# First block of a fused state-space kernel: order of loads, modulation and weight splits changed

## The diff under test

SyncE loads the shift and scale columns of the modulation weight (512 of 1536) ahead of x, and the other columns behind the small vectors. ScalarE's SiLU of c waits for c alone. The first block's modulate goes from GpSimd to VectorE. The splits, which stood in one run of 17 pairs ahead of the mean square, are placed in groups around the path: pair 0 ahead of the modulate, 1 to 5 around the mean square, 6 to 10 between the time-step input and the time steps, 11 and 12 behind the time steps, 13 to 16 at the end of step 0; ScalarE's heads follow the same order. The magnitudes of the gates and the scaling of the output weights move back as well (the latter to the ends of steps 0 and 1). TensorE projects the first two tiles of step 0 ahead of the transposes of the decays.

```diff
         # SyncE
-            sp.dma_start(cs_t[:, :, :], c_t).then_inc(s["mod_in_loaded"], 16)
-            sp.dma_start(wm.rearrange("p (k n) -> p k n", k=KH), w_mod.rearrange("(k p) n -> p k n", p=P)
-                         ).then_inc(s["mod_in_loaded"], 16)
+            sp.dma_start(cs_t[:, :, :], c_t).then_inc(s["c_loaded"], 16)
...
+            load_wm(slice(0, T), s["wm_loaded0"])
             sp.dma_start(xt[:, :, :], x[0:T, :].rearrange("(c p) n -> p c n", p=P)).then_inc(s["x_loaded"], 16)
...
+            load_wm(slice(T, MOD), s["wm_loaded1"])
         # GpSimd
             norm_power(0)
-            modulate(0, 0, 0)
-            modulate(0, 0, 1)
             rms_power(0)
         # ScalarE
-            act.wait_ge(s["mod_in_loaded"], 16 * 2)
+            act.wait_ge(s["c_loaded"], 16)
...
-            for n in range(WT // 2):
+            def head_weights(n):
...
+            for n in range(4):
+                head_weights(n)
             squares(0)
+            for n in range(4, 6):
+                head_weights(n)
             scale_h(0)
-
-            act.wait_ge(s["wo_loaded"], 16)
-            for t in range(YT):
-                act.activation(w_o[:, t, :], w_o[:, t, :], ACT.Copy, scale=mn_c[:, t:t + 1]).then_inc(s["wo_ready"], 1)
+            for n in range(6, 11):
+                head_weights(n)
...
             softplus_parts(0)
+            head_weights(11)
+            head_weights(12)
             decay_exp(0)
...
+                if first_run and k == 0:
+                    for n in range(13, WT // 2):
+                        head_weights(n)
+                    scale_wo(range(YT // 2))
+                if first_run and k == 1:
+                    scale_wo(range(YT // 2, YT))
         # VectorE
+            def first_modulate():
+                dve.wait_ge(s["xn_done"], 4)
+                dve.wait_ge(s["row_loaded"], 16)
+                dve.tensor_tensor(xt[:, :, :], xt[:, :, :], mod_row[:, 1:2, :].broadcast_to([P, NC, HID]), ALU.mult
+                                  ).then_inc(s["h_done"], 1)
+                dve.wait_ge(s["h_done"], 1)
+                dve.tensor_tensor(xt[:, :, :], xt[:, :, :], mod_row[:, 0:1, :].broadcast_to([P, NC, HID]), ALU.add
+                                  ).then_inc(s["h_done"], 1)
+
+            token_norm_a(0)
+            take_mod(0, mm)
+            dve.wait_ge(s["mod_fix"], 1)
+            add_one(1)
+            token_norm_b(0)
...
+            take_mod(1, misc)
+            take_mod(2, yp)
+            split_weights(0)
+            first_modulate()
+            for n in range(1, 4):
+                split_weights(n)
             token_ms(0)
+            split_weights(4)
+            split_weights(5)
...
             split_tokens(0, 0, 0)
             split_tokens(0, 0, 1)
+            rest_of_mod()
             time_step_input(0)
+            for n in range(6, 11):
+                split_weights(n)
             time_steps(0, 0)
+            split_weights(11)
+            split_weights(12)
...
                     if isinstance(b, int) and k == 1:
                         dve.wait_ge(s["inj_set"], NC)
+                        dve.wait_ge(s["w_ready"], WT)
...
+                if isinstance(b, int) and b == 0 and k == 0:
+                    for n in range(13, WT // 2):
+                        split_weights(n)
         # TensorE
             for n, bank in enumerate((mm, misc, yp)):
+                pe.wait_ge(s["wm_loaded1" if n else "wm_loaded0"], 16)
...
             project_dt(0, 0, KH)
+            for n in range(2):
+                project(pj[n], 0, 2 + n, 2 * KH).then_inc(s["pj_ready"], 1)
             transpose_decays(0)
...
-                if new:
+                if new and not (first_run and k == 0):
                     project_tile(0)
...
-                if new:
+                if new and not (first_run and k == 0):
                     project_tile(1)
```

More of the change, by code:

```diff
@@ L141, in mamba_phase @@
         s = {n: sem(n) for n in (
-            "const_set consts inj_set mod_in_loaded small_loaded c_silu w_head mod_sign mod_ready mod_fix mod_stored wo_loaded "
+            "const_set consts inj_set c_loaded wm_loaded0 wm_loaded1 small_loaded c_silu w_head mod_sign mod_ready mod_fix mod_stored wo_loaded "
             "w_ready wo_ready neg_a_ready "
@@ L204, in _, with load_wm @@
             sp.sem_inc(s["o_stored"], 16)
-            sp.dma_start(cs_t[:, :, :], c_t).then_inc(s["mod_in_loaded"], 16)
-            sp.dma_start(wm.rearrange("p (k n) -> p k n", k=KH), w_mod.rearrange("(k p) n -> p k n", p=P)
-                         ).then_inc(s["mod_in_loaded"], 16)
+            sp.dma_start(cs_t[:, :, :], c_t).then_inc(s["c_loaded"], 16)
+            def load_wm(cols, done):
+                sp.dma_start(wm.rearrange("p (k n) -> p k n", k=KH)[:, :, cols],
+                             w_mod.rearrange("(k p) n -> p k n", p=P)[:, :, cols]).then_inc(done, 16)
+            load_wm(slice(0, T), s["wm_loaded0"])
             sp.dma_start(xt[:, :, :], x[0:T, :].rearrange("(c p) n -> p c n", p=P)).then_inc(s["x_loaded"], 16)
@@ L442, in _, with scale_wo @@
                                    scale=ln1_c[:, kk:kk + 1]).then_inc(s["w_head"], 1)
+            def scale_wo(tiles):
+                act.wait_ge(s["wo_loaded"], 16)
+                for t in tiles:
+                    act.activation(w_o[:, t, :], w_o[:, t, :], ACT.Copy, scale=mn_c[:, t:t + 1]).then_inc(s["wo_ready"], 1)
             def squares(i):
@@ L491, in slot @@
                 m, u = At(b, j - 1), At(b, j - 3)
+                first_run = isinstance(b, int) and b == 0
                 if nxt and at.st == 7:
@@ L585, in token_ms @@
                 dve.tensor_scalar(ms[:, :], ssq[:, :], 1.0 / HID, EPS, ALU.mult, ALU.add).then_inc(s["ms_done"], 1)
[L587 to L591, removed]
             def take_mod(n, bank):
@@ L599, in add_one, with rest_of_mod, split_weights @@
                                   ).then_inc(s["mod_fix"], 1)
[L601 to L619, removed]
+            def rest_of_mod():
+                dve.wait_ge(s["mod_fix"], 4)
+                add_one(4)
+                for n, o in enumerate((2, 5)):
+                    g = mod_s[:, o * HID:(o + 1) * HID]
+                    mag = mod_a[:, 2 * n * HID:(2 * n + 1) * HID]
+                    sgn = mod_a[:, (2 * n + 1) * HID:(2 * n + 2) * HID]
+                    dve.scalar_tensor_tensor(mag, g, -1.0, g, ALU.mult, ALU.max).then_inc(s["mod_sign"], 1)
+                    dve.wait_ge(s["mod_sign"], 3 * n + 1)
+                    dve.tensor_scalar(mag, mag, 0.25, None, ALU.max).then_inc(s["mod_sign"], 1)
+                    dve.tensor_scalar(sgn, g, 0.0, 2.0, ALU.is_ge, ALU.mult).then_inc(s["mod_sign"], 1)
+                    dve.wait_ge(s["mod_sign"], 3 * n + 3)
+                    dve.scalar_tensor_tensor(g, sgn, -1.0, mag, ALU.add, ALU.mult).then_inc(s["mod_fix"], 1)
+            def split_weights(n):
                 for kk in range(KH):
@@ L624, in _ @@
                                              ALU.mult, ALU.subtract).then_inc(s["w_ready"], 1)
+            def first_modulate():
[11 more added lines that the diff above has]
+            token_norm_b(0)
+            dve.wait_ge(s["consts"], 5)
+            for c in range(NC):
+                dve.tensor_copy(inj[:, c * CH:(c + 1) * CH], ident[:, :]).then_inc(s["inj_set"], 1)
+            take_mod(1, misc)
[4 more added lines that the diff above has]
+                split_weights(n)
             token_ms(0)
+            split_weights(4)
+            split_weights(5)
             def conv_start(ch, dst, bank, step, q, halo_count):
```

## What the kernel has to compute

```python
mod = (_silu(L0_c) @ L0_wmod).reshape(L0_c.shape[0], 6, 1, -1)
sa, ca, ga, sb, cb, gb = (mod[:, 0], mod[:, 1], ..., mod[:, 5])
ga = (2 * (ga >= 0) - 1) * jnp.maximum(jnp.abs(ga), 0.25)      # gb likewise
h = _layernorm(x) * (1 + ca) + sa
x = x + ga * _L0_attn_ref(h, ...)
h = _layernorm(x) * (1 + cb) + sb
x = x + gb * _L0_ffn_ref(h, ...)

def mamba2(xn, ...):                  # called with rmsnorm(h, ln1_w)
    xz = xn @ in_proj_w.T
    z, xBC, dt_proj = ...             # 2048, 2176 and 32 columns
    xc = silu(conv(xBC) + conv_b)     # 4 taps along the tokens
    dt = softplus(dt_proj + dt_bias)
    A = -exp(A_log)
    # per token: state = exp(A dt) state + dt x B^T ;  y = state C + D x
    y = rmsnorm(y * silu(z), mnorm_w)
    return y @ out_proj_w.T
```

## Baseline

| | before |
|---|---|
| time, median of 3 (us) | 1574.47 (1573.55 to 1576.06) |
| profiled execution: time, span (us) | 1576.8, 1575.0 |
| mean granted TensorE clock, share of full | 0.951 |
| TensorE busy, of the span | 1397.4 us, 89% |
| VectorE busy | 1182.7 us, 75% |
| GpSimd busy | 960.6 us, 61% |
| ScalarE busy | 818.9 us, 52% |

### One profiled run, no edit

The page is one execution under the profiler, slowest core; times in us unless marked ns, Lnnn a source line. Parts: engine busy times, 40 slices in busy tenths (PEclk is TensorE's granted clock), DMA queues, the critical chain, the costliest instruction groups (busy, mean ns, idle before and its releaser), DMA issues. The chain is left out here.

```text
span 1575.0 us, 30858 instructions
## 1 busy us (share of the span) xinstructions
PE 1397.4 (89%) x10236; PEld 1126.1 (72%) x10236; DVE 1182.7 (75%) x2378; ACT 818.9 (52%) x2063; POOL 960.6 (61%) x701
## 2 busy tenths in 40 slices
PE   1579999999998999999999999999996699999994
PEld 0457777777776777777777777777774588888884
DVE  5488888888888987887888889888882455555552
ACT  4446656655565565565656655655562533333320
POOL 4069668866876886687679658867785122222222
PEclk7689999999999999999999999999998799999997
DMA  7223323423332232324233323423331401111110
GB/s 239 73 97 109 103 89 107 134 82 89 125 113 88 90 126 81 105 92 143 84 98 122 103 79 101 128 76 96 119 98 51 154 27 55 60 53 60 53 34 27
DMA packets 82780, 148.10 MB, mean 94 GB/s; under 512 B 9400, under 2 KB 47032, under 8 KB 82624
## 3 DMA queue, kind: packets, MB, share of 16 engines
q1 hardware_dynamic: 82624, 146.17, 29.5%
HBM read 131.44 MB, written 13.66 MB: 92 GB/s over the span
## 5 line engine op out<-in xcount | busy, mean ns | idle before, releaser
L370 POOL TENSOR_TENSOR dec<-dec,g_s 128x512 f32<-128x512 f32 x256 | 322.1, 1279 | 294.3 <-DVE w_end L735 199.5
L525 ACT ACTIVATE xw<-xdt,w_end 128x64 f32<-128x64 f32 x1024 | 257.8, 335 | 159.5 <-DVE w_end L735 149.9
L732 DVE TENSOR_TENSOR_SCAN dec<-a_bc,inj 128x512 f32<-128x512 f32 x256 | 297.4, 1202 | 19.9 <-issue 7.5
L646 DVE SCALAR_TENSOR_TENSOR xc<-pj,cw,xc 128x509 f32<-128x509 f32 (+2 forms) x384 | 257.2, 738 | 0.0
L858 PE MATMUL pj<-h_hi,w_hi 128*128 128x512 f32 x512 | 226.3, 442 | 33.8 <-DVE xc L646 33.6
L1000 PE MATMUL oa<-w_o,yb 128*128 128x256 f32 x1024 | 232.7, 380 | 0.0
L1000 PEld LDWEIGHTS oa<-w_o,yb 128*128 128x128 f32 x1024 | 192.6, 190 | 27.2 <-issue 0.2
L858 PE MATMUL pj<-h_lo,w_hi 128*128 128x512 f32 x512 | 207.8, 406 | 0.0
L858 PE MATMUL pj<-h_hi,w_lo 128*128 128x512 f32 x512 | 207.6, 405 | 0.0
L385 POOL TENSOR_TENSOR yb<-yb,xc 128x512 f32<-128x512 f32 x128 | 163.3, 1276 | 6.5 <-DVE xc L742 6.3
L395 POOL TENSOR_TENSOR acc<-acc,sq 128x512 f32<-128x512 f32 x120 | 154.5, 1288 | 10.6 <-POOL acc L395 7.1
(11 more groups left out here) (193 smaller groups left out, 2629.1 us busy)
## 6 DMA issues: line engine op xcount, KB each, us to landing
a_bc<-decay_scratch SPq DMA_DIRECT2D x128, 512.0 KB, 3.6
p_bc<-product_scratch SPq DMA_DIRECT2D x128, 256.0 KB, 4.0
dec<-w_in SPq DMA_DIRECT2D x17, 256.0 KB, 4.6
xt<-x SPq DMA_DIRECT2D x8, 512.0 KB, 4.3
h_scratch<-xt SPq DMA_DIRECT2D x8, 512.0 KB, 5.7
o_scratch<-o_acc SPq DMA_DIRECT2D x8, 512.0 KB, 6.1
x<-o_scratch SPq DMA_DIRECT2D x8, 512.0 KB, 3.9
hb<-h_scratch SPq DMA_DIRECT2D x8, 512.0 KB, 4.9
```

Of the source, the lines that this page charges most:

```text
L370: pool.tensor_tensor(d, d, g_s[:, m.q, :], ALU.mult).then_inc(s["m_done"], 1)
L525: last = act.activation(xw[:, c, h * HD:(h + 1) * HD], xdt[:, m.buf, c, h * HD:(h + 1) * HD], ACT.Copy, scale=w_end[:, m.buf, c, h:h + 1])
L646: dve.scalar_tensor_tensor(dst[:, off:T], bank[0:rows, 0:T - off], cw[0:rows, ch, k:k + 1], dst[:, off:T], ALU.mult, ALU.add).then_inc(ste ...
L732: dve.tensor_tensor_scan(dec[:, m.buf, h, :], a_bc[:, h, :], inj[:, :], 0.0, ALU.mult, ALU.add).then_inc(s["scan_done"], 1)
```

## On the chip

The edit hardly moved the run time (-0.46%).

The changed kernel takes 1566.76 us (median of 5, 1563.45 to 1571.08) against 1574.05 before (5 runs): a ratio of 0.9954, with a 95% interval of 0.9940 to 0.9968, or 7.3 us less.

What follows compares the result with a forecast made beforehand. TensorE is busy almost throughout the steady loop, so what counts is how much earlier the first block reaches it. Terms 14 - 2 + 1.5 - 5 + 1.5 = 10 us gave 1564.5 us, range 1559.5 to 1569.5.

Steps and rivals of the forecast that it cites:

- The modulate and the mean square, 14 us earlier: First block: modulated tokens 15 us earlier with the modulate on VectorE; six splits before the mean square give back about 1.
- Loading its columns first: Modulation row: should still land near 20, same bytes queued ahead; earlier column loads alone gain nothing.
- Five pairs of splits ahead of the time steps, 2 us back: Between time-step input and time steps: 4.0 us of splits where VectorE idled 1.94, leaving decays stored 12 us earlier.
- The last four pairs ahead of the first scan, first scan near 63.5: End of step 0: split pairs behind ScalarE's tail cost about 5 us in all; first scan 9 us earlier.
- Two tiles projected early, 1 to 2 us saved: First block's convolution finds its two tiles ready and saves 1 to 2 us.
- Behind the first scan, 1 to 2 us recovered: After the first scan: work waits on TensorE's projections rather than this scan alone, recovering 1 to 2 us.
- The other side, output weights that hold up the decay store and a scaling of them that delays the next convolutions: Later 2 MB load delays decay store and broadcasts, ScalarE's scaling the convolutions; costing 10 and 2 more: 1576.5; slower 0.03.

## Review

### Why the prediction was right, and which terms were not

The change made the kernel 7.3 us faster (0.9954, interval 0.9940 to 0.9968); 10 us were forecast, as 1564.5 us, and 1566.76 were measured. The main cause of the gain is the place of the weight splits on VectorE (and of ScalarE's heads, which follow the same order): with 13 of the 17 pairs moved behind the mean square, the first block's mean square starts at 25.60 us instead of 39.26. The main cause of what was lost of it is the later request for the output weights (2 MB, at 43.76 us instead of 27.39), which held up the store of the decays and, behind it, the move of C to other partitions that the scores need: with these weights asked for at 18.69 us the kernel takes 1562.85 us.

- *The modulate and the mean square, 14 us earlier.* Measured 13.7. The forecast of 1.3 us for each half of the modulate on VectorE met 1.23, and the modulation row did land near 20 us (20.82 against 19.95 before). Loading its columns first brought nothing, as forecast: the store of its values was issued at 11.01 instead of 15.33, but the row's load, which waits for that store, at 17.30 instead of 16.77, since the store now went out right behind the eight weight loads and landed only after 6.3 us (read from the traces; no run took this part alone).
- *Why.* The prediction credited these 15 us to the modulate's move to VectorE, with 1 us taken off for the splits left ahead of the mean square, and noted only that splits ran beside GpSimd's multiply, which took 15.13 us. The runs separate the two. With the modulate put back on GpSimd in the new order, the multiply takes 2.34 us, the mean square starts at 27.65 and the median is only 2.1 us longer. With the modulate moved to VectorE in the old order, the mean square still comes behind all 17 pairs of splits and heads, at 36.40, and the time falls by 2.4 us (0.3 to 4.4). Neither the engine nor the modulate's own time carries the gain; the order of the splits and heads does. The number of this term held because the change moved both at once; the reason given for it did not.
- *Five pairs of splits ahead of the time steps, 2 us back.* Measured 2.0: from 13.7 earlier to 11.7 earlier. The decays were ready at 51.2, where 51 had been forecast.
- *The last four pairs ahead of the first scan, first scan near 63.5.* The splits ended at 63.72. The scan started at 64.55, because the broadcast of the decays landed only then: 8.0 us earlier than before instead of 9.
- *Two tiles projected early, 1 to 2 us saved.* Nothing was saved: without them the kernel takes 1565.58 us, the same ratio. They do bring the first scan forward by 2.3 us, and then the scores wait for the move of C.
- *Behind the first scan, 1 to 2 us recovered.* This step failed. The scan's 8.0 us became 7.7 at step 2. The prediction said that TensorE's projections set the pace there; the move of C did, which landed at 69.5, 7.0 us after its issue (2.2 before), while TensorE did 0.42 us of work between 60 and 70. In the profiles of all six kernels step 2 starts 13.75 to 13.77 us behind the copy of the scores, however early the first scan was, so what reaches step 2 is what the scores gain.
- *The other side, output weights that hold up the decay store and a scaling of them that delays the next convolutions.* The mechanism of the first half was there, and cost less than the 12 us that were set down for it. The store went out 5.0 us after the decays were ready, through a step that had not been seen: not the store itself stands in the queue, but SyncE, which waits to load x until the tokens' store behind the output weights has landed. With the output weights asked for at 18.69 us the time is 3.9 us shorter and step 2 starts 3.7 us earlier: more than the 2.3 us by which the forecast missed. ScalarE's scaling, the other half, ended its first part at 66.38, ahead of the scores, and set nothing.

The store of 512 KB that was issued 0.4 us behind the 2 MB of output weights lands after 11.6 us, about 1.3 us after them; in the kernel before, where it was issued 10.1 us behind them, it takes 2.8. Of the DMA the Trainium skill says, in "DMA: Bandwidth & Descriptors" under "Queues, rings and completion order", that each DMA engine consumes the descriptors of a ring in order. The trace agrees: the store did not overtake the weights.

### What to carry to other kernels

A long instruction that overlaps a run of another engine's work may be waiting for that run: look at where it ends, not only at how long it is, and move the run before the instruction. After the critical path of a prologue is shortened, follow every load that the reordering moved to its new time, with all that stands behind it in the issuing engine's program; a bulk load that was harmless in an idle stretch can land in front of the one small transfer that the next stage needs. A single gain counts where the steady part takes over (here from step 2 on), not where it arises.

### What the runs showed of the hardware

GpSimd made next to no headway beside VectorE's splits, which read two tensors from SBUF. In the kernel before, the splits ran from 19.34 to 32.87 without a gap and the multiply ended at 35.08, 2.21 us after them; alone it takes 2.34. So at most 0.13 us of its work was done beside them: it was not slowed, it was held off from its start at 19.95 until the last of the 34 splits was done. The Trainium skill, in "SBUF — State Buffer" under "SBUF: two separate sides", tells of a port pair that VectorE and GpSimd share and says "The shared pair is an exclusive lock, not a bandwidth split"; the trace agrees with the lock, and adds that the waiting engine was not served between VectorE's instructions.

TensorE's granted clock is down after the idle stretch that the move of C left: 1.00 (2.4 GHz) from 56 to 60 us, with TensorE busy, 0.50 (1.2 GHz) from 64 to 75, in the later part of the idle stretch and in the work behind it. Timeline of the kernel after, TensorE, the last matmul of its kind ahead of the idle and one behind it:

```profile
59.04 0.39 PE L903 MATMUL pj<-h_hi,w_hi 128*128 128x512 f32 x1
...
73.74 0.63 PE L903 MATMUL pj<-h_hi,w_hi 128*128 128x512 f32 x1
```

The same matmul takes 0.63 us instead of 0.39, and the eight of the scores take 2.04 us, against 1.13 in the kernel with the early output weights, which idled 2.40 us there and had 1.00 granted. The late transfer thus cost 0.9 us more on the path (an estimate, 2.04 less 1.13), on top of the wait. With the output weights asked for early the clock falls too, to 0.50 from 66 us, but behind the scores; from 79.5 to 82, around the scan of step 2 at 81.72, it is 0.97, where the kernel after has 0.50 from 80 to 85.6, around its own at 85.42.
